# Two-layer graph attention: byte masks, 20 dense and 44 sorted tiles, and rows of layer 0 put in order by GpSimd

## The diff under test

- 20 tiles are dense in layer 1 (five groups) and 44 are sorted.
- Masks are bytes (float8) instead of 16-bit words. The packing puts two neighbouring rows into the two bytes of a word, so that eight operations of VectorE, each with the bit mask `0x0101 << k`, unpack what sixteen did; the and/xor of layer 1 run over half as many words.
- Layer 0 stores its result only once. Once the lists are ordered, GpSimd loads the sorted tiles of that result and scatters their rows to `x_after_layer0_sorted`, in the order of the lists.
- In layer 1 ScalarE issues the load of these rows into `sout` (now four buffers); VectorE divides and adds in one operation; GpSimd's scatter to `out` adds nothing.
- In some places an engine increments a semaphore that nobody waits for, between a wait and the instruction behind it.

```diff
-ND = 24
+ND = 20
...
-            adj_f = sb("adj_f", [P, 2, N], f16)
-            adjT = sb("adjT", [P, 2, T, P], u16)
-            adjT_h = adjT[:, :, :, :].bitcast(f16)
+            adj_f = sb("adj_f", [P, 2, N], f8)
+            adjT = sb("adjT", [P, 2, T, P // 2], u16)
+            adjT_h = adjT[:, :, :, :].bitcast(f8)
...
-                    if off == SPARSE:
-                        sp.dma_start(out_v[:, bass.ds(t + off, 1), :].rearrange("p o n -> p (o n)"),
-                                     x1[:, b, :]).then_inc(x1_out[b], 16)
...
+                for b in range(NX):
+                    pool.wait_ge(x1_out[b], 16 * (NS // NX))
+
+                def order_rows(m):
+                    pool.wait_ge(xs_in[m % SH], 16 * (m // SH + 1))
+                    pool.indirect_dma_start(x1s_d, bass.IndirectOffsetOnAxis(ap=rank[:, m:m + 1], axis=0),
+                                            HV[:, T + m % SH, 0:D], None).then_inc(xs_out[m % SH], 16)
+
+                for m in range(NS):
+                    if m >= SH:
+                        pool.wait_ge(xs_out[m % SH], 16 * (m // SH))
+                    pool.dma_start(HV[:, T + m % SH, 0:D], x1_d[SP0 + m, :, :]).then_inc(xs_in[m % SH], 16)
+                    if m >= 2:
+                        order_rows(m - 2)
+                order_rows(NS - 2)
+                order_rows(NS - 1)
+                for i in range(SH):
+                    pool.wait_ge(xs_out[i], 16 * (NS // SH))
...
+                        act.sem_inc(quarters_seen, 1)
                         nc.scalar.activation(adj_f[:, b, q * QC:(q + 1) * QC], adj_i[:, q, :],
-                                             ACT.Copy).then_inc(conv_done, 1)
+                                             ACT.Copy, saturate=False).then_inc(conv_done, 1)
...
-                    for k in range(BITS):
+                    for k in range(HALF):
                         dst = adjT[:, b, :, k * WPB:(k + 1) * WPB]
-                        if k <= 14:
-                            i = nc.vector.tensor_scalar(dst, words, 1 << k, 14 - k, ALU.bitwise_and,
+                        if k <= 6:
+                            i = nc.vector.tensor_scalar(dst, words, PAIR << k, 6 - k, ALU.bitwise_and,
                                                         ALU.logical_shift_left)
...
                     for q in range(Q):
                         pe.wait_ge(conv_done, t * Q + q + 1)
+                        pe.sem_inc(quarters_due, 1)
...
-            adjp = sb("adjp", [P, 2, UB * CB, GC], u16)
-            adjp_h = adjp[:, :, :, :].bitcast(f16)
-            adjn = sb("adjn", [P, 2, CB, GC], u16)
+            adjp = sb("adjp", [P, 2, UB * CB, GC // 2], u16)
+            adjp_h = adjp[:, :, :, :].bitcast(f8)
+            adjn = sb("adjn", [P, 2, CB, GC // 2], u16)
...
-                        sout[:, m % 2, :], None, compute_op=ALU.add).then_inc(so_out[m % 2], 16)
+                        sout[:, m % NOUT, :], None).then_inc(so_out[m % NOUT], 16)
...
-                    nc.scalar.activation(sout[:, m % 2, :], sacc[:, m % 2, 0, 0:D], ACT.Copy,
-                                         scale=srd[:, m % 2:m % 2 + 1]).then_inc(so_ready, 1)
+                def load_rows(m):
+
+                    if m >= NOUT:
+                        act.wait_ge(so_out[m % NOUT], m // NOUT * 16)
+                    act.dma_start(sout[:, m % NOUT, :], x1s_d[m * P:(m + 1) * P, :]).then_inc(x1s_in[m % NOUT], 16)
...
+                def add_x1(m):
+                    dve.wait_ge(srd_ready, m + 1)
+                    dve.wait_ge(x1s_in[m % NOUT], 16 * (m // NOUT + 1))
+                    nc.vector.scalar_tensor_tensor(sout[:, m % NOUT, :], sacc[:, m % 2, 0, 0:D],
+                                                   srd[:, m % 2:m % 2 + 1], sout[:, m % NOUT, :],
+                                                   ALU.mult, ALU.add).then_inc(so_ready, 1)
...
-    pack_w[rows, rows % 8] = 2.0 ** (rows // 8)
+    pack_w[rows, rows // 2 % 8] = 2.0 ** (rows // 16 + 8 * (rows % 2))
```

More of the change, by code:

```diff
@@ L53, in two_layer_graph_attention @@
     f32, f16 = mybir.dt.float32, mybir.dt.float16
-    bf16, u16, i32 = mybir.dt.bfloat16, mybir.dt.uint16, mybir.dt.int32
+    u16, i32 = mybir.dt.uint16, mybir.dt.int32
+    f8, f8e5 = mybir.dt.float8e4, mybir.dt.float8e5
     ALU = mybir.AluOpType
@@ L68, in two_layer_graph_attention @@
     WPB = P // BITS
+    HALF = BITS // 2
+    PAIR = 0x0101
     ROW = D + 2
@@ L107, in two_layer_graph_attention @@
     h1_d = nc.dram_tensor("h1_row", (T, P), f32).ap()
+    x1s_d = nc.dram_tensor("x_after_layer0_sorted", (NS * P, D), f32).ap()
     x_v = x.rearrange("(t p) d -> p t d", p=P)
@@ L238, in two_layer_graph_attention @@
             conv_done = sem("conv_done")
+            quarters_seen = sem("quarters_seen")
+            quarters_due = sem("quarters_due")
+            masks_due = sem("masks_due")
+            keys_due = sem("keys_due")
             pack_done = sem("pack_done")
@@ L271, in two_layer_graph_attention @@
             x1_out = [sem(f"x1_out{i}") for i in range(NX)]
+            xs_in = [sem(f"xs_in{i}") for i in range(SH)]
+            xs_out = [sem(f"xs_out{i}") for i in range(SH)]
             hh_out = [sem(f"hh_out{i}") for i in range(NX)]
@@ L277, in two_layer_graph_attention @@
             SPARSE, DENSE = SP0, -NS
-            def stored(n):
-                return 32 * min(n, NS // NX) + 16 * max(0, n - NS // NX)
             CONVERTS = list(range(T - 2 * Q * 4 - 4, T - 4, 4))
@@ L381, in _ @@
                 for b in range(NX):
-                    sp.wait_ge(x1_out[b], stored(T // NX))
+                    sp.wait_ge(x1_out[b], 16 * (T // NX))
                     sp.wait_ge(hh_out[b], 16 * (T // NX))
@@ L574, in take_packed @@
                     words = pk[:, pb, :].rearrange("p (t w) -> p t w", w=WPB)
-                    for k in range(BITS):
+                    for k in range(HALF):
                         dst = adjT[:, b, :, k * WPB:(k + 1) * WPB]
-                        if k <= 14:
-                            i = nc.vector.tensor_scalar(dst, words, 1 << k, 14 - k, ALU.bitwise_and,
+                        if k <= 6:
+                            i = nc.vector.tensor_scalar(dst, words, PAIR << k, 6 - k, ALU.bitwise_and,
                                                         ALU.logical_shift_left)
                         else:
-                            i = nc.vector.tensor_scalar(dst, words, 1 << k, k - 14, ALU.bitwise_and,
+                            i = nc.vector.tensor_scalar(dst, words, PAIR << k, k - 6, ALU.bitwise_and,
                                                         ALU.logical_shift_right)
@@ L768, in counts @@
                     return (16 * ((t + 1) // NPK) or None, 16 * ((t - 1) // NX + 1),
-                            stored((t - 1) // NX) or None, 3 * (t - 1) or None, offset(t - 2))
+                            16 * ((t - 1) // NX) or None, 3 * (t - 1) or None, offset(t - 2))
                 def body(k, off, lists):
@@ L774, in body @@
                         step(k * UN + j, j, k * 16 + 16 * ((j + 1) // NPK),
-                             k * 16 + 16 * (done + 1), k * 32 + 32 * done,
+                             k * 16 + 16 * (done + 1), k * 16 + 16 * done,
                              k * 3 * UN + 3 * (j - 1), off, lists=lists,
@@ L867, in keys @@
                         pe.wait_ge(keys_used, t - 1)
+                    pe.sem_inc(keys_due, 1)
                     nc.tensor.matmul(kps[b][:, :], ones[:, :], keypos[:, :], start=True, stop=False)
@@ L897, in aggregate @@
                         pe.wait_ge(ysb_ready, t - 1)
+                    pe.sem_inc(masks_due, 1)
                     for jb in range(T):
@@ L963, in two_layer_graph_attention @@
         OUT_LAG = 5
+        NOUT = 4
         slots = slot_counts(N, NS, P)
@@ L987, in ended @@
                 return NS
-            return sum(1 for m in range(NS - 1) if q > at[m + 1] + 3)
+            return sum(1 for m in range(NS - 1) if q > at[m + 1] + min(4, slots[m + 1] - 1))
         def awaited(q):
@@ L1003, in two_layer_graph_attention @@
             Vn = sb("Vn", [P, T, 2, ROW], f16)
-            adjp = sb("adjp", [P, 2, UB * CB, GC], u16)
-            adjp_h = adjp[:, :, :, :].bitcast(f16)
-            adjn = sb("adjn", [P, 2, CB, GC], u16)
-            adjn_h = adjn[:, :, :, :].bitcast(f16)
-            adjn_b = adjn[:, :, :, :].bitcast(bf16)
+            adjp = sb("adjp", [P, 2, UB * CB, GC // 2], u16)
+            adjp_h = adjp[:, :, :, :].bitcast(f8)
+            adjn = sb("adjn", [P, 2, CB, GC // 2], u16)
+            adjn_h = adjn[:, :, :, :].bitcast(f8)
+            adjn_b = adjn[:, :, :, :].bitcast(f8e5)
             pkg = sb("pkg", [P, 2, G, T // 2 * WPB], u16)
@@ L1023, in two_layer_graph_attention @@
             sacc = sb("sacc", [P, 2, 2, DV], f32)
-            sout = sb("sout", [P, 2, D], f32)
+            sout = sb("sout", [P, NOUT, D], f32)
             e8 = sb("e8", [P, 2, 2, BS], f32)
```

(39 more changed lines are left out.)

## The program it belongs to

```python
# layer 0
h = relu(layernorm(x)); Wh = h @ W
e = (Wh @ a[:F])[:, None] + (Wh @ a[F:])[None, :]
x = x + leaky_relu(softmax(where(adj == 0, -1e9, e), axis=1) @ Wh, 0.2)
# layer 1
h = relu(layernorm(x))
e = leaky_relu(h @ a1[:d] + (h @ a1[d:]).T, 0.01)
x = x + softmax(where(adj > 0, e, -9e15), axis=1) @ h
```

## Baseline

| | |
|---|---|
| median of 3 runs | 2120.28 us (2108.11 to 2122.19) |
| profiled execution | 2116.72 us, span 2114.8 us |
| TensorE busy | 1945.8 us (92%) |
| VectorE busy | 1333.5 us (63%) |
| ScalarE busy | 1000.2 us (47%) |
| GpSimd busy | 676.6 us (32%) |
| DMA | 395.10 MB, mean 187 GB/s |

### One profiled run, no edit

One profiled execution on the slowest core, in us unless ns is written; L12 is line 12 of the kernel. 1 busy time (PEld: TensorE's weight loads), 2 busy tenths in 40 slices (PEclk: granted clock), 3 DMA queues, 4 the chain that ended last, 5 costly groups with the idle time before them and its releaser, 6 DMA issues. The chain is left out here.

```text
span 2114.8 us, 54786 instructions
## 1 busy us (share of the span) xinstructions
PE 1945.8 (92%) x21419; PEld 1654.8 (78%) x21419; DVE 1333.5 (63%) x5303; ACT 1000.2 (47%) x1397; POOL 676.6 (32%) x475
## 2 busy tenths in 40 slices
PE   6899999999999999996599995787899999999988
PEld 5668888888888888885488884576778888878876
DVE  6576676666667656764144343697767767676765
ACT  6794544444344454454155542466434444344433
POOL 0000000000000000004300002578888888888884
PEclk9999999999999999997699997799999999999999
DMA  7447776876677587696388853444333333333332
GB/s 269 153 165 266 288 266 222 303 257 244 254 277 268 215 296 267 240 353 206 115 290 305 292 183 94 99 112 128 88 98 90 101 87 94 85 90 86 97 78 52
DMA packets 142815, 395.10 MB, mean 187 GB/s; under 512 B 23698, under 2 KB 96724, under 8 KB 109876
## 3 DMA queue, kind: packets, MB, share of 16 engines
q1 hardware_dynamic: 117220, 336.61, 44.7%
q0 software_dynamic: 25424, 56.42, 11.6%
HBM read 353.51 MB, written 39.45 MB: 186 GB/s over the span
## 5 line engine op out<-in xcount | busy, mean ns | idle before, releaser
L902 PE MATMUL banks<-HV,adjT 128*128 128x257 f16 x8192 | 977.1, 280 | 43.0 <-issue 37.7
L902 PEld LDWEIGHTS banks<-HV,adjT 128*128 128x128 f16 x8192 | 808.8, 100 | 194.9 <-issue 48.6
L1541 PE MATMUL banks<-Vp,adjp 128*128 128x257 f16 x3072 | 606.5, 279 | 74.5 <-DVE Vn L1353 36.7
L1541 PE MATMUL banks<-Vn,adjn 128*128 128x257 f16 x3072 | 607.0, 279 | 9.4 <-issue 8.8
L1182 POOL DMA_INDIRECT gat<-h_of_layer,rec x383 | 553.2, 1444 | 139.6 <-issue 110.8
L410 ACT ACTIVATE adj_f<-adj_i 128x2048 f16<-128x2048 int32 x256 | 473.9, 1897 | 4.6 <-DMA adj_i<-in_adj 4.6
L1541 PEld LDWEIGHTS banks<-Vp,adjp 128*128 128x128 f16 x3072 | 302.6, 99 | 135.6 <-DVE adjp L1393 52.7
L1217 ACT ACTIVATE adjn<-h1bc,nh 128x512 bf16<-128x512 f32 x384 | 253.0, 713 | 288.2 <-PE banks L1541 199.8
L1541 PEld LDWEIGHTS banks<-Vn,adjn 128*128 128x128 f16 x3072 | 304.4, 99 | 61.3 <-issue 11.2
L399 POOL DMA_INDIRECT sorted_lists<-rec,rank x40 | 39.1, 978 | 882.5 <-DVE rank L824 870.6
L475 ACT ACTIVATE std<-mv,eps 128x1 f32<-128x1 f32 x64 | 18.9, 295 | 406.7 <-DVE mv L639 394.7
(11 more groups left out here) (155 smaller groups left out, 1327.6 us busy)
## 6 DMA issues: line engine op xcount, KB each, us to landing
adj_i<-in_adj SPq DMA_DIRECT2D x256, 1024.0 KB
h_of_layer<-hh SPq DMA_DIRECT2D x64, 129.0 KB, 3.4
hs<-h_of_layer SPq DMA_DIRECT2D x64, 129.0 KB
xt<-in_x SPq DMA_DIRECT2D x64, 128.0 KB, 5.2
packed_adj<-pk SPq DMA_DIRECT2D x64, 128.0 KB, 5.1
x_after_layer<-x SPq DMA_DIRECT2D x64, 128.0 KB, 3.4
HV<-in_x SPq DMA_DIRECT2D x7, 1024.0 KB, 11.9
gat<-h_of_layer,rec POOLq DMA_INDIRECT x383
```

The costliest lines, as they stand in the source:

```text
L902: last = nc.tensor.matmul(acc[b][:, 0:DV], adjT_h[:, b, jb, :], V0[:, jb, s, 0:DV], start=(jb == 0 and s == 0), stop=(jb == T - 1 and s == 1))
L1541: mm = nc.tensor.matmul(bank[2 * i + part][:, 0:DV], m[:, i * P:(i + 1) * P], V[:, j, s, 0:DV], start=(j == 0 and s == 0), stop=(j == T - ...
```

## Measured

Run time went up by 1.6%.

The changed kernel takes 2153.11 us (median of 10 runs, 2142.88 to 2178.13) against 2122.78 us before (10 runs): a ratio of 1.0155, 95% interval 1.0112 to 1.0198. The ratio is that of the means, without the run of 2178.13 us, which fell in a slower state. Its profiled execution has a span of 2145.7 us, 30.9 us more than before.

A forecast was written before the change was run, and what follows sets the result against it. Layer 1 was taken as bound by TensorE and GpSimd together, with TensorE's five groups (587 us) and GpSimd at 676 us after the change. 2120 - 117 - 10 + 8 + 5 = 2006 us, put at 2010 for coupling; range 1965 to 2055.

The forecast's parts named there:

- a dense group less (117 us): Layer 1: one dense group of four tiles removed, saving 117 us of TensorE time.
- a coupling of GpSimd and TensorE: Between these two engines some coupling was expected to remain, raising the summed 2006 us to 2010 us.
- Gathers shrink to about 1.15 us, and GpSimd's part to 676 us.: Layer 1: 421 gathers at 1.45 us with the gap, 610 us, plus 44 plain scatters, 66 us.
- about 770 us: GpSimd in layer 1 before the change: 383 gathers of 1.44 us, 111 us of gaps, 40 adding scatters.
- TensorE needs 117 us for each group that is left: Layer 1: five remaining dense groups at 117 us each, 587 us of TensorE.
- forecast 10 us shorter: First dense group of layer 1: 10 us saved through less VectorE work.
- four more scatters (5 us): Layer 0: TensorE nearly stops during list scatters, so four more cost 5 us.
- its strongest way to the other side: Layer 0: row sorting starves TensorE, some 130 us lost, about 2140 us; chance of slower 0.06.
- The row sorting: Layer 0: 88 GpSimd transfers of about 1.3 to 1.7 us, fitting into the 200 us left, off the path.
- Layer 0 gets 13 us longer.: Layer 0: four more sorted tiles add 8 us of key passes and 5 us of list scatters.
- Bytes as weights run at the same rate.: TensorE: byte masks as weights were taken at the same matmul rate, with no time added.

## Review

### Why the prediction was wrong

The prediction was 2010 us (1965 to 2055), from a dense group less (117 us) and a GpSimd whose gathers get shorter, with 4 us allowed for a coupling of GpSimd and TensorE. The measured time was 2153 us, a ratio of 1.0155 to the kernel before.

The main cause: GpSimd's transfers, freed from VectorE, follow each other every 1.25 us, and in that rhythm TensorE's issue is held up. Inside the groups of layer 1 it stalled for 114 us where it had stalled for 7, and twice as many multiplications ran at 1.2 GHz (363 instead of 178, at 0.215 us instead of 0.111: 19 us). That eats the group: -118 + 107 + 19 is about the +7 us that layer 1 shows. With a pause that puts the gathers 1.40 us apart the kernel took 2104 us instead of 2153 and had 56 us of stalls; at 1.72 us there were none, with everything else of the change in place (and 2191 us, because GpSimd then set the end).

Point by point:

- "Gathers shrink to about 1.15 us, and GpSimd's part to 676 us." The size was right: they took 1.118 us, and busy time and issue gaps of gathers and scatters add up to 658 us. (The "about 770 us" of the kernel before, counted in the same way, are 758; the rest was waiting.) The work nevertheless spread over 802 us, because GpSimd now waited for VectorE's row sums, which stand in one program with the masks and so follow TensorE. VectorE's unpacking does stretch the gathers (3.23 us under it, 0.95 us free). The Trainium skill, "SBUF — State Buffer", in the warning on DVE blocking DMA, says that GpSimd can't write its descriptors while VectorE runs an operation of a two-port mode; these two gathers agree with it, though no trace tells the mode of an operation.
- "TensorE needs 117 us for each group that is left, and 4 us cover its coupling with GpSimd." This is the step that failed. It took 146 to 164 us for the later ones, and the first, forecast 10 us shorter, took 184 us instead of 177. The prediction took the stretched gathers for a pure cost. They also kept GpSimd's transfers apart, and TensorE running: before, only 81 of 680 us had six or more transfers started within 8 us; after, 223 us had, and 86 of the 114 us of stalls began there.
- The evidence lay in the trace before: while the lists were scattered every 1.27 us, TensorE made 4 multiplications in 10 us. The prediction charged this to four more scatters (5 us) and, as its strongest way to the other side, to the row sorting. The row sorting did little harm: TensorE was still slow in its first 16 us (15 multiplications from 1110 to 1120 us) and then ran free, with transfers as dense as in those 16 us up to 1134 us and a pair every 2.9 us (median) over the whole sorting; the tiles beside it took 15.9 to 16.4 us. The rhythm of the list scatters came back in layer 1, where the prediction had no term for it.
- "Layer 0 gets 13 us longer." It was 24.5 us: four more sorted tiles at 2.8 us each (18.7 against 15.9) are 11 us instead of 8, and the tile during the list scatters grew by 12 us (76.2 against 64.2). The 5 us for four more scatters were about right: in the kernel before with only the 20/44 split, that tile took 70.4 us. The other 6 us came with the slow beginning of the row sorting, which the sum had off the path. With a pause of 0.66 us behind each of these scatters that tile was as short as its neighbours, layer 0 ended 62 us earlier, and the kernel took 2112 us.
- "Bytes as weights run at the same rate." Right: 5466 multiplications in 400 us of layer 0 against 5483.
- "One dense group less pays 117 us." Not by itself: the kernel before with only the 20/44 split took 2139 us, with the chain of waits on GpSimd's gathers (1.31 us each, and 0.3 us of issue between them). What the byte masks do at the old split, no run shows.

By arithmetic alone, 2153 less 107 us of added stalls in layer 1, 19 us at the lower clock and some 12 us in layer 0 is 2015 us, near the forecast; no run shows that time. Where stalls were fewer, TensorE waited longer for VectorE (from 1400 to 2080 us, 61 us with gathers 1.40 us apart and 168 us with 1.72, against 22 in the changed kernel), and the lower clock stayed: with 1.72 us some 420 multiplications ran at it without any stall. The shortest group with 44 sorted tiles took 133 us, not 117.

What holds up TensorE's issue is not settled. Not the byte masks, the split waits (those put ahead of semaphore increments) or ScalarE's loads, which were all there when the stalls were gone; not the bytes moved either, since the list scatters, with rows of 108 bytes, stopped TensorE more than gathers of 1 KB rows at the same rhythm. Dense transfers alone seem not to be enough: while the rows were sorted, transfers of GpSimd (half of them plain loads) ran about 0.9 us apart from 1104 to 1134 us, and TensorE was slow up to 1119.7 us and free from there on (windows of the kernel after: stretch, busy us and instructions of PE, PEld, DVE, ACT and POOL, TensorE clock, DMA share, GB/s):

```profile
1110.00:1120.00 10.00, 4.55 (x15) 1.56 (x15) 0.00 (x0) 0.00 (x0) 8.18 (x12) 0.50 0.45 144
1120.00:1130.00 10.00, 10.00 (x82) 8.00 (x81) 0.02 (x1) 0.00 (x0) 8.48 (x12) 0.79 0.44 144
```

TensorE's place in its program may be the other half. The trace has loads of 16,384 bytes on an instruction queue that keep step with it and are taken for its program here: none from 190 to 930 us, while it repeats loops of layer 0; two during the list scatters, the last at 1080 us, some 30 multiplications before TensorE came free, and then none up to 1290 us; 40 from 1400 to 2080 us in layer 1. Of the stall time in layer 1, 63% begins 80 to 120 multiplications after such a load, where 28% of the multiplications lie (39% in the kernel with pauses between the list scatters). So the stalls may be a program that comes late beside dense transfers, but that is not shown: none of these loads lies in the long stall from 1743 to 1751 us, for one (the nearest are at 1734.5 and 1756.9 us, about 1 us long), in which the pauses of up to 1 us repeat at a step of about 0.7 us. The Trainium skill, "Runtime: NRT & Kernel Launch", section on instruction fetch mechanics, says that crossing such a block is mostly hidden; the kernel before agrees, with 1024 multiplications from 1623 to 1738 us across ten such loads and no stall. Whether it holds beside denser transfers, no run tells.

### What to carry to other kernels

An engine that feeds transfers can be too fast for another one, as here. Before a change that takes a brake off GpSimd, look in the trace for a stretch where its indirect transfers already run back to back, and read what TensorE does there: that is the price list of the new rhythm. If TensorE stands with "issue" as the only reason, space the transfers out (here 0.15 us for a gather gave 40 to 50 us back), and look for the pace at which neither of the two sets the end alone.

### What the runs showed of the hardware that was not expected

- Indirect transfers of GpSimd 1.27 us apart slowed TensorE to 4 multiplications in 10 us in layer 0; 1.89 us apart they cost nothing (138 and 141 in 10 us). Beside the transfers of the row sorting, 0.9 us apart and half of them plain loads, TensorE was slow up to 1119.7 us and then ran free, so the spacing isn't all that counts.
- In layer 1, gathers 1.25 us apart came with stalls once five or more transfers had been started within 8 us (all but 1 us of the stalls of the six kernels); at 1.72 us apart there were none.
- In stretches with such stalls the granted clock of TensorE fell to 0.5, that is 1.2 GHz: from 1060 to 1120 us in layer 0, and to a mean of 0.92 from 1600 to 1800 us in layer 1 (0.99 before).
